# Seven gather groups per round instead of eight, with the eight experts kept in the round

## The chip, the cores and the metric

The kernel runs on one core of one Trainium2 chip. The metric is the device time of one execution in microseconds (us), taken as the median of several runs. One further execution was recorded by the hardware profiler; every row quoted below comes from that one. The engines are PE (TensorE matmul), PEld (TensorE weight load, which overlaps PE), DVE (VectorE), ACT (ScalarE), POOL (GpSimd) and SP (SyncE); a name with a q behind it (SPq, ACTq, POOLq) is that engine's instruction queue.

## What is computed

A graph layer is followed by a mixture-of-experts layer. `x` has 12,500 nodes of 256 features, and there are 200,000 edges sorted by destination. The destinations are drawn as 12500 * u^2, so that low node numbers have many more edges than high ones.

```python
def graph(feat, weight1, src, dst):
    agg = segment_sum(feat[src], dst, num_segments=12500)
    return relu((agg + feat) @ weight1)

def experts(tokens):                      # 8 experts, the best 2 of each token
    out = tokens
    for e in range(8):
        h = gelu(tokens @ w1[e] + b1[e])
        out = out + combine[:, e:e + 1] * (h @ w2[e] + b2[e])
    return out

x = x + graph(layernorm(x), weight1, src, dst)
x = x + experts(layernorm(x))
```

## The kernel before, in words

**Stages.** First the normalised rows of all nodes are written to a table in DRAM, each as a high and a low half in f16 (about the first 107 us). Then the main part runs, and at its end two units of expert work without gathers.

**Groups and rounds.** The edges are cut into 392 groups of 512 (`GROUP`), and the kernel goes through them from the highest destinations to the lowest. A round holds `SLOTS` = 8 groups, each with a slot of its own in SBUF; there are `ITERS` = 49 rounds. For each group POOL issues four indirect DMAs (line 361), each of which gathers 128 rows of the table by the indices that SP loaded (line 323). PE multiplies each of the four chunks with a one-hot matrix that DVE built (line 499) and adds the product to the sums of the current tile of 128 nodes (`sum_group`, line 753). Where a group reaches over the end of a tile, PE sums it once more for the next tile (four matmuls more), DVE takes the finished tile out of PSUM (`park_tile`, line 530), and SP stores it (line 276). There are 98 tiles.

**Units.** Two finished tiles are a pair. A unit (49, and a last one without a front) takes a pair through the graph product, the residual, the normalisation, the router and the eight experts. It has eight parts, one per expert: `part(m, u)` on PE holds `hidden` (12 matmuls, line 782) and `output` (12 matmuls, line 798) and, by `u`, the logits (835), the transposes of the sums (812, 816), the graph product (825), the transpose of the combine weights (864), the bias product (870) and the transposes of the normalised tokens (848). DVE has its own `part`: among others the split of the hidden values (602), the adding of the outputs (618), and the scaling and `normalize` (651) in part 6, which PE's part 7 waits for (`normed_ready`, line 844).

**Order.** On PE and DVE the order is written out: in a round in which a pair is ready, `walk(it, u)` (the summing of group `u`) stands ahead of `part(m, u)` for `u` from 0 to 7; in a round without a ready pair only the walks run. PE, DVE and SP each keep their own count of finished tiles.

**What ties the engines.** POOL waits ahead of a gather for its slot (`slot_free[u]`, line 369), which PE frees with the first matmul of the group after (`(u - 1) % SLOTS`, line 765), and for the indices (line 358). PE waits for the gathered rows (line 764). SP loads the indices of slot `u` for the next round once this round's rows are there (lines 322 to 324), and at the start of a round first issues the loads of the next unit (`next_unit`), behind a wait for DVE's `base_ready`. In the first round DVE also makes the low parts of the expert weights in eight pieces (`low_weights`, line 512), one behind each walk; PE waits for all eight ahead of its second round (line 883).

Of the kernel before, what the change touches and what calls it, by code (L numbers as in the profile page):

```python
# [38 lines left out]
NODES, EDGES, EXPERTS = 12500, 200000, 8  # L39
# [1 line left out]
ROWS = TILES * P  # L41
CHUNKS = 4
GROUP = CHUNKS * P
SLOTS = 8
ITERS = -(-EDGES // (GROUP * SLOTS))
GROUPS = ITERS * SLOTS
RING = 4
PAIRS = TILES // 2
UNITS = PAIRS + 1
D2, P2 = 2 * D, 2 * P  # L50
assert SLOTS == EXPERTS
LN_TILES = 7
LN_BATCHES = TILES // LN_TILES
LN_BUFFERS = 4
# [1 line left out]
MAXES = 2 * D  # L56
assert MAXES >= GROUPS + SLOTS
EPS = 1e-5
# [9 lines left out]
def build(nc, x, src, dst, group_max, gw, router_t, w1, b1, w2, b2, out):  # L68
# [7 lines left out]
    with ExitStack() as stack:  # L76
        def sbuf(name, cols, dtype=F32, parts=P):
            return stack.enter_context(nc.sbuf_tensor(name, [parts, cols], dtype))
# [24 lines left out]
        ones_col = sbuf("ones_col", 1)  # L103
        idx = sbuf("idx", SLOTS * CHUNKS, I32)
        onehot = sbuf("onehot", RING * CHUNKS * P, F16)
# [25 lines left out]

        rows = arena[:, 0:SLOTS * CHUNKS * D].bitcast(F16)
        at = SLOTS * CHUNKS * D
# [240 lines left out]
        def _(v):  # L374
# [119 lines left out]
            def one_hot(group, i):  # L494

                s = v.snap(step, min_val=0, max_val=GROUPS + TILES + 2)
                v.wait_ge(onehot_free, s + 1)
                at = (s & (RING - 1)) * (CHUNKS * P)
                v.scalar_tensor_tensor(  # L499
                    onehot[:, bass.ds(at, CHUNKS * P)].rearrange("p (c n) -> p c n", n=P),  # L500
                    node_wide[:, 0:P].unsqueeze(1).to_broadcast([P, CHUNKS, P]),
                    tile_base[:, bass.ds(i, 1)],
                    dst_f[:, bass.ds(group * CHUNKS, CHUNKS)].unsqueeze(2).to_broadcast([P, CHUNKS, P]),
                    ALU.add, ALU.is_equal).then_inc(onehot_ready, 1)
                v.reg_add(step, step, 1)

            def low_weights(u):

                raw, hi, lo = ((raw_w1, w1_hi, w1_lo), (raw_w2, w2_hi, w2_lo))[u // 4]
                at = slice(u % 4 * (WCOLS // 4), (u % 4 + 1) * (WCOLS // 4))  # L510
                v.wait_ge(w_hi, u // 4 + 1)
                v.tensor_tensor(lo[:, at], raw[:, at], hi[:, at].bitcast(F32), ALU.subtract).then_inc(w_lo, 1)

            def tile_value():
                return v.snap(tile, min_val=0, max_val=TILES)

            def prepare(group, u):


                one_hot(group, tile_value())  # L520
                with v.If(ends_left(u) > 0):
                    one_hot(group, v.snap(tile, min_val=0, max_val=TILES - 1) + 1)

            def park_tile():

                v.wait_ge(onehot_free, v.snap(used, min_val=1, max_val=GROUPS + TILES + 2) + RING)
                i = v.snap(tile, min_val=0, max_val=TILES - 1)
                v.wait_ge(in_dram, i * 16 + 16)
                at = (i & 1) * 512
                v.tensor_reduce(staged[:, bass.ds((i & 1) * D, D)],  # L530
                                sums[:, bass.ds(at, 2 * D)].rearrange("p (h d) -> p d h", h=2),
                                mybir.AxisListType.X, ALU.add).then_inc(parked, 1)
                v.reg_add(tile, tile, 1)
                v.reg_add(used, used, 1)

            def walk(it, u):

                v.reg_add(used, used, 1)
                with v.While(lambda: ends_left(u) > 0):
                    park_tile()  # L540
                    v.reg_sub(count[u], count[u], 1)
                    with v.If(ends_left(u) > 0):
                        one_hot(it * SLOTS + u, v.snap(tile, min_val=0, max_val=TILES - 1) + 1)
                if u == SLOTS - 1:
                    load_ends(it + 1)
                prepare(it * SLOTS + u + 1, (u + 1) % SLOTS)

            def walk_alone(group):

                v.reg_add(used, used, 1)  # L550
                with v.While(lambda: v.snap(here, min_val=0, max_val=TILES) > 0):
                    park_tile()
                    v.reg_sub(here, here, 1)
                    with v.If(v.snap(here, min_val=0, max_val=TILES) > 0):
                        one_hot(group, v.snap(tile, min_val=0, max_val=TILES - 1) + 1)
                v.reg_load(here, ends[0:1, bass.ds(group + 1, 1)])
                one_hot(group + 1, tile_value())
                with v.If(v.snap(here, min_val=0, max_val=TILES) > 0):
                    one_hot(group + 1, v.snap(tile, min_val=0, max_val=TILES - 1) + 1)
# [95 lines left out]
            def part(m, u, has_front=True):  # L655

                if u == 1:
                    read_logits(m)
                if u == 2:
                    combine_weights(m)  # L660
                if u == 3 and has_front:
                    residual(m)
                if u == 6 and has_front:
                    scale(m, range(9, SQRT_STEPS))
                    normalize(m)
                add_output(m, u)
                if u == 1:
                    top_experts(m)
                if u == 4:
                    if has_front:  # L670
                        scale(m, range(0, 5))
                if u == 5:
                    if has_front:
                        scale(m, range(5, 9))
                if u == EXPERTS - 1 and has_front:
                    v.wait_ge(tok_hi_ready, m + 1)
                    v.tensor_tensor(tok_lo[:, :], ps_t[:, :], tok_hi[:, :].bitcast(F32),
                                    ALU.subtract).then_inc(tok_lo_ready, 1)
                hid_low(m, u)
                if u == EXPERTS - 1 and has_front:  # L680
                    v.wait_ge(normed_ready, m + 1)
                    v.tensor_tensor(base[:, :], x1[:, :], normed, ALU.add).then_inc(base_ready, 1)
                if u == 5:
                    add_bias(m)

            def unit_value():
                return v.snap(unit, min_val=0, max_val=UNITS - 1)
# [4 lines left out]
            v.reg_mov(used, 0)  # L692
            load_ends(0)
            prepare(0, 0)
            for u in range(SLOTS):
                walk(0, u)
                low_weights(u)
            with nc.Fori(1, ITERS, engines=[v.engine], head_slot={v.engine: 0}) as it:
                v.reg_mov(limit, tile_value() >> 1)
                with v.If(v.snap(unit) < v.snap(limit)):  # L700
                    m = unit_value()
                    for u in range(SLOTS):
                        walk(it, u)
                        part(m, u)
                    v.reg_add(unit, unit, 1)
                with v.Else():
                    v.reg_mov(here, count[0])
                    with v.Fori(0, SLOTS) as u:
                        walk_alone(it * SLOTS + u)
                    load_ends(it + 1)  # L710
# [11 lines left out]
        def _(pe):  # L722
# [40 lines left out]
            def walk(it, u, first_round=False):  # L763
                pe.wait_ge(row_in[u], (it + 1) * (16 * CHUNKS))
                sum_group(u, False, None if first_round and u == 0 else (u - 1) % SLOTS)
                with pe.While(lambda: ends_left(u) > 0):
                    pe.reg_alu(bank, bank, 512, ALU.bitwise_xor)

                    pe.wait_ge(parked, pe.snap(tile1, min_val=1, max_val=TILES + 1))
                    sum_group(u, True)  # L770
                    pe.reg_add(tile1, tile1, 1)
                    pe.reg_sub(count[u], count[u], 1)
# [101 lines left out]
            def unit_value():  # L874
                return pe.snap(unit, min_val=0, max_val=UNITS - 1)
# [8 lines left out]
            with pe.Fori(1, ITERS) as it:  # L884

                pe.reg_mov(limit, (pe.snap(tile1, min_val=1, max_val=TILES + 1) - 1) >> 1)
                with pe.If(pe.snap(unit) < pe.snap(limit)):
                    m = unit_value()
                    for u in range(SLOTS):
                        walk(it, u)  # L890
                        part(m, u)
                    pe.reg_add(unit, unit, 1)
                with pe.Else():
                    for u in range(SLOTS):
                        walk(it, u)
                load_ends(it + 1)
# [123 lines left out]
```

## Time and profile before

| | |
|---|---|
| median of 3 runs | 2145.57 us (2144.79 to 2147.34) |
| profiled execution, its device time | 2152.03 us |
| its span, first to last instruction | 2150.2 us |
| PE busy | 1928.1 us (90%) |
| PEld busy | 1611.2 us (75%) |
| DVE busy | 1527.9 us (71%) |
| POOL busy | 1494.7 us in 1568 gathers |
| mean granted PE clock | 0.993 |

The profiled execution lies 6.5 us over the median. Of its span, 1.8 us lie outside. Matmuls are pipelined and their ends are modelled, so that PE's busy time counts overlapping ones as one; the spacing of their starts tells how fast PE really goes. POOL's busy time leaves out the 0.3 us in which it takes the next gather.

### The profile page before, as it was taken

The page shows a single profiled execution, that of the slowest core. Times are in us where ns is not written, and L with a number is a line of the kernel's source. Part 1 is how long each engine was busy: PE and PEld are TensorE (multiplying, and loading weights), DVE is VectorE, ACT ScalarE, POOL GpSimd, SP SyncE. Part 2 cuts the span into 40 slices and gives each one's busy share as a digit, 9 for nine tenths or more (in the row PEclk, how much of TensorE's full clock was granted, in tenths as well). Part 3 has the DMA queues.
Part 4 walks back from the last instruction along what each step waited for, and adds up shares of the span by engine and source line. Part 5 has one row for each costly group of instructions (what it writes and reads, how often), then busy time and mean ns, then how long its engine had stood idle before and what let it go on. Part 6 is the DMA issues. An engine that isn't in the chain of part 4 may idle for free.

```text
span 2150.2 us, 54622 instructions
## 1 busy us (share of the span) xinstructions
PE 1928.1 (90%) x13652; PEld 1611.2 (75%) x13653; DVE 1527.9 (71%) x4099; ACT 723.6 (34%) x1514; POOL 1495.6 (70%) x1577
## 2 busy tenths in 40 slices
PE   0049999999999999999999999999999999999999
PEld 0018888788878878878778778777878778788788
DVE  9847777777777777776776767676767666666666
ACT  6713333333233333333333333333333333333234
POOL 0077777777777777777777777777777777777750
PEclk9999999999999999999999999999999999999999
DMA  6664454454444544544444444444444444444430
GB/s 255 249 190 143 141 146 141 139 146 139 138 144 137 144 137 138 145 135 139 142 133 139 142 132 135 139 134 130 140 131 136 137 132 132 134 131 130 135 106 16
DMA packets 210008, 302.74 MB, mean 141 GB/s; under 512 B 88376, under 2 KB 155968, under 8 KB 209984
## 3 DMA queue, kind: packets, MB, share of 16 engines
q0 software_dynamic: 75264, 205.62, 33.3%
q1 hardware_dynamic: 118832, 70.63, 11.2%
q10 hardware_dynamic: 15888, 26.22, 3.4%
q8 instruction: 9, 0.15, 0.0%
q14 instruction: 15, 0.12, 0.0%
HBM read 263.27 MB, written 39.06 MB: 141 GB/s over the span
## 4 chain that ended last, share of the span: by engine, by line
POOL 67%; issue 25%; PE 3%; DVE 3%; POOLq 1%; ACT 1%; DMA 0%; DVEq 0%; ACTq 0%
POOL arena L361 67%; DVE stats L417 1%; POOLq L353 1%; PE ps_h_odd L782 1%; PE ps_y_odd L798 1%; PE ps_h_even L782 1%; PE ps_y_even L798 1%; ACT arena L917 0%; DVE ln_mv L430 0%; DVE ln_work L229 0%; DVE ln_work L228 0%; DVE ln_rstd L230 0%; POOLq L367 0%; DMA feature_table<-arena 0%; DVE arena L436 0%
## 5 line engine op out<-in xcount | busy, mean ns | idle before, releaser
L361 POOL DMA_INDIRECT arena<-feature_table,idx x1568 | 1494.7, 953 | 584.9 <-issue 477.7
L753 PE MATMUL sums<-arena,onehot 128*128 128x512 f16 x1960 | 507.9, 387 | 91.8 <-DMA arena<-feature_table,idx 65.3
L499 DVE SCALAR_TENSOR_TENSOR onehot<-node_wide,tile_base,dst_f 128x512 f32 x491 | 359.0, 748 | 113.3 <-issue 65.4
L753 PEld LDWEIGHTS sums<-arena,onehot 128*128 x1960 | 180.2, 98 | 285.2 <-issue 159.2
L957 ACT ACTIVATE ps_h_odd<-ps_h_odd,b_sb 128x256 f32<-128x256 f32 x400 | 162.3, 445 | 567.2 <-PE ps_h_odd L782 567.2
L957 ACT ACTIVATE ps_h_even<-ps_h_even,b_sb 128x256 f32<-128x256 f32 x400 | 162.5, 444 | 537.3 <-PE ps_h_even L782 537.3
L602 DVE TENSOR_TENSOR hid_lo<-ps_h_odd,hid_hi 128x512 fp32r<-128x512 f32 x200 | 138.1, 691 | 159.8 <-ACT hid_hi L962 157.9
L602 DVE TENSOR_TENSOR hid_lo<-ps_h_even,hid_hi 128x512 fp32r<-128x512 f32 x200 | 137.8, 689 | 109.3 <-ACT hid_hi L962 107.7
L782 PE MATMUL ps_h_even<-tok_hi,w_hi 128*128 128x256 f32 x800 | 192.3, 322 | 10.1 <-issue 8.0
L782 PE MATMUL ps_h_odd<-tok_hi,w_hi 128*128 128x256 f32 x800 | 190.9, 320 | 1.7 <-issue 1.7
L782 PEld LDWEIGHTS ps_h_even<-tok_hi,w_hi 128*128 128x128 f32 x800 | 132.6, 192 | 65.7 <-issue 50.2
L782 PE MATMUL ps_h_even<-tok_lo,w_hi 128*128 128x256 f32 x800 | 161.9, 284 | 0.0
L798 PE MATMUL ps_y_odd<-w_hi,hid_hi 128*128 128x256 f32 x804 | 160.9, 281 | 0.8 <-DVE hid_lo L602 0.8
L782 PE MATMUL ps_h_even<-tok_hi,w_lo 128*128 128x256 f32 x800 | 161.6, 283 | 0.0
L782 PE MATMUL ps_h_odd<-tok_lo,w_hi 128*128 128x256 f32 x800 | 160.8, 282 | 0.0
L798 PE MATMUL ps_y_odd<-w_hi,hid_lo 128*128 128x256 f32 x804 | 160.2, 280 | 0.0
L782 PE MATMUL ps_h_odd<-tok_hi,w_lo 128*128 128x256 f32 x800 | 160.1, 281 | 0.0
L798 PE MATMUL ps_y_odd<-w_lo,hid_hi 128*128 128x256 f32 x804 | 159.9, 280 | 0.0
L798 PE MATMUL ps_y_even<-w_hi,hid_hi 128*128 128x256 f32 x800 | 159.5, 281 | 0.0
L798 PE MATMUL ps_y_even<-w_hi,hid_lo 128*128 128x256 f32 x800 | 159.2, 280 | 0.0
L798 PE MATMUL ps_y_even<-w_lo,hid_hi 128*128 128x256 f32 x800 | 158.6, 279 | 0.0
L782 PEld LDWEIGHTS ps_h_odd<-tok_hi,w_hi 128*128 128x128 f32 x800 | 132.3, 190 | 29.0 <-issue 11.4
(127 smaller groups left out, 3355.8 us busy)
## 6 DMA issues: line engine op xcount, KB each, us to landing
arena<-feature_table,idx POOLq DMA_INDIRECT x1568
out<-acc_out ACTq DMA_DIRECT2D x51, 256.0 KB
arena<-in_x SPq DMA_DIRECT2D x14, 896.0 KB, 5.8
feature_table<-arena ACTq DMA_DIRECT2D x14, 896.0 KB, 3.9
edge_sums<-arena SPq DMA_DIRECT2D x98, 128.0 KB
self_rows<-feature_table SPq DMA_DIRECT2D x49, 256.0 KB
arena<-edge_sums SPq DMA_DIRECT2D x49, 256.0 KB
x<-in_x SPq DMA_DIRECT2D x49, 256.0 KB
```

Source lines behind the costliest of these rows:

```text
L353: pool.sem_inc(pool_passed, 1)
L361: pool.indirect_dma_start(rows[:, c * 2 * D:(c + 1) * 2 * D], None, table, bass.IndirectOffsetOnAxis(ap=idx[:, c:c + 1], axis=0)).then_inc ...
L417: ins = v.bn_stats(stats[:, 6 * t:6 * t + 6], ln_x[k][:, t * D:(t + 1) * D])
L499: v.scalar_tensor_tensor(onehot[:, bass.ds(at, CHUNKS * P)].rearrange("p (c n) -> p c n", n=P), node_wide[:, 0:P].unsqueeze(1).to_broadcas ...
L602: v.tensor_tensor(hid_lo[:, at], ps_h[e & 1][:, :], hid_hi[:, at].bitcast(F32), ALU.subtract).then_inc(hid_lo_ready, 1)
L753: mm = pe.matmul(sums[:, bass.ds(b, 2 * D)], onehot[:, bass.ds(a + j * P, P)], rows[:, c * 2 * D:(c + 1) * 2 * D], start=(first and j == 0 ...
L782: mm = pe.matmul(ps_h[e & 1][:, f * P2:(f + 1) * P2], w[:, wcol(e, k, f):wcol(e, k, f) + P], t[:, k * P2:(k + 1) * P2], start=(n == 0), st ...
L798: mm = pe.matmul(ps_y[e & 1][:, h * D:(h + 1) * D], t[:, at:at + P], w[:, wcol(e, k):wcol(e, k) + D], start=(n == 0), stop=(n == 3 * HALVE ...
L957: g = act.activation(ps_h[e & 1][:, f * P2:(f + 1) * P2], ps_h[e & 1][:, f * P2:(f + 1) * P2], ACT.Gelu, bias=b1_sb[:, e * HALVES + f:e * ...
```

## The change

`SLOTS` goes from 8 to 7. The groups stay 512 edges and remain 392 in number; they now make 56 rounds of 7. A unit keeps its eight parts in one round: in a round with a unit, walks 0 to 6 stand ahead of parts 0 to 6, and part 7 follows part 6 with no walk between. The low parts of the weights are still made in eight pieces, the eighth without a walk. The buffers for rows and indices shrink by one slot.

```diff
-SLOTS = 8
+SLOTS = 7
 ITERS = -(-EDGES // (GROUP * SLOTS))
 GROUPS = ITERS * SLOTS
...
-assert SLOTS == EXPERTS
+WEIGHT_PARTS = 8
...
-            for u in range(SLOTS):
-                walk(0, u)
+            for u in range(WEIGHT_PARTS):
+                if u < SLOTS:
+                    walk(0, u)
                 low_weights(u)
...
                 with v.If(v.snap(unit) < v.snap(limit)):
                     m = unit_value()
-                    for u in range(SLOTS):
-                        walk(it, u)
+                    for u in range(EXPERTS):
+                        if u < SLOTS:
+                            walk(it, u)
                         part(m, u)
...
                 with pe.If(pe.snap(unit) < pe.snap(limit)):
                     m = unit_value()
-                    for u in range(SLOTS):
-                        walk(it, u)
+                    for u in range(EXPERTS):
+                        if u < SLOTS:
+                            walk(it, u)
                         part(m, u)
```

## Rows read from the trace of the kernel before

**Rows 1.** The chain that ended last, share of the span by engine (the page)

```profile
POOL 67%; issue 25%; PE 3%; DVE 3%; POOLq 1%; ACT 1%; DMA 0%; DVEq 0%; ACTq 0%
```

**Rows 2.** Waits of all engines: who waited for whom, total us, times, longest

```profile
POOL arena L361 <- issue: 477.7, 1567, 0.3
POOL arena L361 <- DMA feature_table<-arena: 107.2, 1, 107.2
PE sums L753 <- DMA arena<-feature_table,idx: 65.3, 56, 10.2
```

**Rows 3.** Timeline of POOL: start us, us, what, idle before; first and last gather

```profile
108.74 1.10 POOL L361 DMA_INDIRECT arena<-feature_table,idx  x1 [107.22 <-DMA feature_table<-arena]
...
2080.22 0.95 POOL L361 DMA_INDIRECT arena<-feature_table,idx  x1 [0.30 <-issue]
```

**Rows 4.** Two stretches: PE, PEld, DVE, ACT, POOL busy (instructions), PE clock, DMA share, GB/s

```profile
205.00:524.54 319.54, 314.48 (x2240) 262.14 (x2241) 242.47 (x617) 103.14 (x224) 242.02 (x255) 1.00 0.50 142
2089.46:2118.73 29.27, 29.27 (x235) 28.15 (x235) 20.11 (x62) 12.86 (x29) 0.00 (x0) 1.00 0.12 36
```

**Rows 5.** Two stretches, line 753 alone: PE busy (matmuls), PEld busy, clock, DMA, GB/s

```profile
205.00:283.15 78.15, 22.57 (x92) 8.25 (x92) 1.00 0.51 145
205.00:524.54 319.54, 91.46 (x368) 33.18 (x368) 1.00 0.50 142
```

**Rows 6.** Timeline of PE: hidden(0) of three units (part 0's first matmuls)

```profile
163.52 0.99 PE L782 MATMUL ps_h_even<-tok_hi,w_hi 128*128 128x256 f32 x2
205.00 0.38 PE L782 MATMUL ps_h_even<-tok_hi,w_hi 128*128 128x256 f32 x1 [0.42 <-issue]
524.54 0.50 PE L782 MATMUL ps_h_even<-tok_hi,w_hi 128*128 128x256 f32 x2 [0.38 <-issue]
```

**Rows 7.** Waits of PE alone, from 205 to 524.5 us, the first of four entries

```profile
PE sums L753 <- issue: 1.9, 7, 0.3
```

**Rows 8.** Timeline of PE at the end, around the last groups

```profile
2083.23 1.03 PE L753 MATMUL sums<-arena,onehot 128*128 128x512 f16 x4 [0.92 <-DMA arena<-feature_table,idx]
2084.54 1.03 PE L753 MATMUL sums<-arena,onehot 128*128 128x512 f16 x4 [0.27 <-issue]
2085.98 0.63 PE L848 MATMUL ps_t<-ident,arena 128*128 128x128 f32 x4 [0.41 <-issue]
...
2089.46 0.50 PE L782 MATMUL ps_h_even<-tok_hi,w_hi 128*128 128x256 f32 x2
...
2096.16 0.39 PE L812 MATMUL ps_t<-ident,arena 128*128 128x128 f32 x2
```

**Rows 9.** Timeline of SP's queue behind the last walk, the load of the last sums

```profile
2088.93 0.40 SPq L288 DMA_DIRECT2D arena<-edge_sums  x1
```

**Rows 10.** Timelines of DVE (normalize) and of PE (walk 7, transposes), unit 1

```profile
237.07 0.74 DVE L651 TENSOR_SCALAR arena<-x,mv,rstd 128x256 f32<-128x256 f32 x2
...
237.38 1.90 PE L753 MATMUL sums<-arena,onehot 128*128 128x512 f16 x8
239.11 0.38 PE L848 MATMUL ps_t<-ident,arena 128*128 128x128 f32 x2
```

**Rows 11.** Timelines of DVE and PE ahead of the second round

```profile
157.04 1.40 DVE L499 SCALAR_TENSOR_TENSOR onehot<-node_wide,tile_base,dst_f 128x512 f32 x2
158.36 1.21 DVE L512 TENSOR_TENSOR w_lo<-arena,w_hi 128x1024 fp32r<-128x1024 f32 x1
160.48 3.59 PE L753 MATMUL sums<-arena,onehot 128*128 128x512 f16 x8 [3.29 <-DVE w_lo L512]
```

**Rows 12.** Two stretches, PE alone: PE busy (matmuls), clock, DMA share, GB/s

```profile
150.00:163.00 13.00, 8.17 (x22) 0.71 0.59 171
163.00:168.00 5.00, 5.00 (x33) 0.74 0.53 142
```

**Rows 13.** Two stretches, line 361 alone: POOL busy (gathers), clock, DMA share, GB/s

```profile
117.00:136.00 19.00, 14.43 (x16) 1.00 0.87 242
1000.00:1019.00 19.00, 14.42 (x16) 1.00 0.44 125
```

## The prediction

> **What bounds the kernel now.** I read the chain that ended last first: 67% of the span is the gather instruction of POOL and 25% is "issue", the 0.3 us that POOL takes between two gathers [rows 1]. Then the waits: from its first gather POOL waits for nothing at all, neither for a free slot nor for indices; the only entries are the table and the issue gaps [rows 2]. So the main part is one unbroken row of 1568 gathers, from 108.74 to 2080.22 + 0.95 = 2081.17 us [rows 3]: 1972.4 us, or 5.03 us per group of four. A round of eight takes 40.3 us. PE waits 65.3 us in all for gathered rows, in 56 pieces [rows 2]: it is not the bound, but it is near to being one. How near is the question of this change.
>
> For that I looked for a stretch in which PE runs unheld. From 205.00 to 524.54 us, eight rounds, each beginning with a unit's first hidden matmul [rows 6], PE waits for no gather: the waits of that stretch have four entries, all of them issue, of which the largest is 1.9 us [rows 7], and its idle time is 319.54 - 314.48 = 5.1 us [rows 4]. It is catching up with a late start. These 319.54 us are therefore PE's own need. A unit without any walk is also there: the stretch of one unit in the end part, 29.27 us, with PE busy all through [rows 4]. Taking eight of these off, 319.54 - 8 x 29.27 = 85.4 us stay for the 368 matmuls of line 753 [rows 5], which are 92 sums of four (64 walks and 28 tile ends): 0.928 us per sum. The first two rounds of them alone give 78.15 - 58.54 = 19.6 us for 23 sums [rows 5], 0.853 us. **PE's need of a round with a unit is 29.27 us plus 0.85 to 0.93 us per sum.** The sums between these two ends differ by tile ends that fall on slots with no other PE work ahead of them; further on tile ends are fewer, so I take 0.91.
>
> **What the change does to the rounds.** The number of gathers, groups, matmuls, tile ends and units stays as it is. What moves is where the units lie. I counted them from the input's sorted destinations, in blocks of 512: with seven groups a round the count of finished pairs is above the count of units from round 1 on up to round 48, so rounds 1 to 48 each hold a unit, and rounds 49 to 55 hold none (with the last pair unfinished until the last group). In rounds 1 to 48 there are 94 tile ends. The same count gives 48 units in rounds 1 to 48 for the kernel before, which are all its rounds but the first.
>
> POOL needs 7 x 5.03 = 35.2 us for a round. PE needs 29.27 + 0.91 x (7 + tile ends): 38.4 us with three ends, 37.5 with two, 35.6 with none. **PE is above POOL in every round with a unit**, and what it loses there cannot be made up: in the last seven rounds PE has 1 us of work per group and waits for POOL again. Before, the same unit was spread over 40.3 us of gathering, which covers it.
>
> **The sum, on the profiled execution's own time.**
> Start of unit 0: at 163.52 us before [rows 6]. The eighth walk of the first round is gone from DVE ahead of the last low part of the weights (its one-hots took 1.3 us to the start of that part) and the first walk of the second round has one sum less at its slow pace (3.59 us for eight matmuls) [rows 11]. Together some 2.5 us earlier: 161.0.
> Units 0 to 47: 48 x 29.27 + 0.91 x (336 + 94) = 1405.0 + 391.3 = 1796.3 us.
> Clock: at 163 to 168 us the granted clock is 0.74 [rows 12], about 1.1 us of loss, which stays.
> Part 7: its transposes wait for `normalize`. Before, walk 7 covers that: in unit 1 normalize is done at 237.81, 0.4 us behind the end of part 6 on PE, which is where the walk begins (237.38) [rows 10]. With no walk between, PE waits such a piece. In the end part, where no walks are, there is no wait. I take 0.15 us per unit, between 0 and 0.7: 7.2 us.
> So unit 48's place, had there been one, is at 161.0 + 1796.3 + 1.1 + 7.2 = 1965.6, and the first walk of round 49 begins some 0.9 us ahead of it. Its first matmul frees the slot of group 349 (a slot is free six groups later), so that POOL starts that gather at 1965.0, and has 43 groups left: 43 x 5.03 = 216.4, to 2181.4. **POOL's end is 100 us later than before**, by slots that PE frees late.
> End part: from POOL's last instruction to the last walk it takes 2083.23 - 2081.17 = 2.1 us [rows 3, 8]: 2183.5. Before, part 7 of unit 47 stood between the last walk and unit 48 (2085.98 to 2089.46, 3.5 us) [rows 8]; now it is done long before. But PE has waited through seven rounds. In the first round, with such gaps, the granted clock came to 0.71 and eight matmuls of a walk took 3.59 us instead of 1.90 [rows 10 to 12]. So the last walk (with its tile end) takes 3.9 us with issue, and unit 48 loses another 1.1 us. The sums of the last pair are needed by the transposes of part 1, 6.7 us behind the start of unit 48 before (2096.16) [rows 8]. The load that feeds them was issued 4.4 us behind the last walk's second piece [rows 8, 9], and is in time by a hair now; I take 0.3 us, at most 2. Then unit 48 and 49 and the rest as before, 2150.2 - 2089.46 = 60.7 us. Sum: 2183.5 + 3.9 + 0.3 + 1.1 + 60.7 = 2249.5 us of span, +99 us.
> The runs shown lie 4.6 us under the span of the profiled one (2145.57 against 2150.2), so the median should be 2245 us, +4.6%.
>
> **What is hidden.** SP loads the indices of a slot for the next round behind `next_unit`, which waits for `base_ready` of the unit before. PE now runs some six groups behind POOL, so this wait ends late against the gathers: about when PE begins walk 0. POOL needs these indices only once PE is at walk 1, more than 4 us later; and a late start of a gather there costs nothing while six groups are in store. In rounds 49 to 55 this wait is gone. DVE is busy 242 us of the 319.5 us [rows 4], 76%, and in a round of 37.5 us with one walk less it stays under 80%.
>
> GpSimd's rate could depend on how busy DVE is, which would let the last seven rounds go faster: but 16 gathers took 14.43 us of POOL while DVE did nothing (117 to 136 us) and 14.42 us in the middle [rows 13]. The Trainium skill (GPSIMD Engine Reference, Key points) says that the two share SBUF interfaces and that DVE instructions with two SBUF inputs contend with GpSimd. By that rule the quiet rounds would be shorter; the trace shows no such gain on a gather, and the sum takes none.
>
> **The rivals.**
> Gathers stay the bound (the other side: not slower). It decides at a PE round of 35.2 us. With 94 ends in 48 rounds a sum would have to cost (35.2 - 29.27) / 8.96 = 0.66 us, and at that or below POOL never waits. Then the end is the last gather at its old place and a shorter end part: 2150.2 - 3.5 + 3.4 = 2150, so 2145 us as a median. For it speaks that PEld is busy only 82% of the stretch (262.14 of 319.54) [rows 4]; against it that PE, with no wait for data, still took 39.9 us a round there. The Trainium skill (Perfetto Trace Analysis, Identifying the Most-Contended Engine) judges the room on TensorE by the share of weight loads and not by matmul busy time. By that rule there are 18% of room, and a round of seven would fit. The spacing of PE's rounds in this trace speaks against it. Chance 6%.
> A cheaper PE: 0.853 us per sum and no wait in part 7. 161.0 + 1405.0 + 366.8 + 1.1 = 1933.9, 31.7 us less than above: 2218 of span, 2213 us. For it: the two clean rounds. Chance 17%.
> A dearer round: part 7 waits 0.7 us or more, since DVE now follows PE without the slack that gather waits gave it, and each sum costs 0.93. 48 x 0.55 + 430 x 0.02 = 35 us more: 2284 of span, 2280 us. For it: normalize is behind part 6 already in the early rounds [rows 10]; against it: it catches up as tile ends get fewer. Chance 12%.
>
> **How the numbers follow.** My forecast, 2245 us, has 62%; not the bound 6%; cheaper 17%; dearer 12%; 3% for something else that makes it faster. The forecast's own spread is some 15 us either way. The range reaches to most of the cheaper and the dearer case: 2208 to 2275 us. A measurement of this kernel can tell 0.2% (4 us) from no change. Slower by more than that: 91%; within: 6%; faster: 3%.
>
> **What would show it.** Right: POOL waits of about 100 us in all for PE (line 753, the slots), none of them behind round 48; from round 2 to round 48 PE waits for no gather; rounds of 36 to 39 us, shorter as tile ends get fewer; from some 1965 us on a stretch of 7 rounds in which PE is busy a third or less; PE's wait ahead of line 848 below 0.5 us. Wrong: a POOL without waits, or rounds of 35.2 us; a unit in one of the rounds 49 to 55; a wait of POOL for indices.

## The result and the profile after

The changed kernel takes 2373.91 us (median of 4 runs, 2372.46 to 2376.21), the kernel before 2145.18 us in the same comparison. The ratio is 1.1065, with a 95% interval from 1.1051 to 1.1078. It is slower, as forecast, but by 229 us and not by 100: the forecast was 2245 us, its range ended at 2275. The profiled execution has a span of 2373.3 us, against 2249.5 us in the sum.

The page of the changed kernel, its first part and the chain that ended last:

```profile
PE 1962.2 (83%) x13652; PEld 1627.8 (69%) x13653; DVE 1531.3 (65%) x4099; ACT 723.4 (30%) x1514; POOL 1486.2 (63%) x1577
...
PEclk9999999999999999999999999999999999975559
...
PE 67%; issue 12%; POOL 6%; DVE 6%; DVEq 4%; ACT 3%; DMA 1%; POOLq 0%; SPq 0%; ACTq 0%
```

The work is the same: as many matmuls, gathers and DVE instructions as before. The chain has changed its owner: POOL had 67% of it [rows 1], now PE has. DVEq, DVE's instruction queue, has 4% where it had nothing. In the last slices the clock is at half.

The waits of the changed kernel, all engines (who waited for whom, total us, times, longest):

```profile
POOL arena L361 <- issue: 476.1, 1459, 1.8
...
POOL arena L361 <- PE sums L755: 235.3, 106, 5.4
...
PE ps_t L850 <- DVE arena L651: 70.9, 48, 2.1
```

Against [rows 2] the second line is new: POOL waits 235 us for slots that PE frees. The third is the surprise: in each of 48 units PE waits for `normalize` (the transposes are line 850 now), 1.5 us in the mean, where the sum had 0.15.

Timeline of PE: hidden(0) of the second unit, of the last unit of a round, and of unit 48; and POOL's last gather:

```profile
208.86 0.38 PE L784 MATMUL ps_h_even<-tok_hi,w_hi 128*128 128x256 f32 x1 [0.41 <-issue]
...
2053.11 0.38 PE L784 MATMUL ps_h_even<-tok_hi,w_hi 128*128 128x256 f32 x1
...
2312.62 0.38 PE L784 MATMUL ps_h_even<-tok_hi,w_hi 128*128 128x256 f32 x1 [1.00 <-issue]
```

```profile
2305.16 0.95 POOL L361 DMA_INDIRECT arena<-feature_table,idx  x1 [0.30 <-issue]
```

From 208.86 to 2053.11 there are 46 rounds: 40.09 us each. The sum had 29.27 + 0.91 x 8.93 = 37.4 us, or 37.5 with part 7's wait. So a round of seven groups takes as long as a round of eight did (40.1 us). These 2.6 us, 48 times over, are some 124 us, about the whole miss (2373.3 - 2249.5 = 123.8). Where they lie, one round shows. DVE ahead of and in part 6, then PE from part 7 to the next round:

```profile
1018.43 0.68 DVE L626 TENSOR_TENSOR acc<-acc,ps_t 128x512 f32<-128x512 f32 x1
1020.53 1.41 DVE L499 SCALAR_TENSOR_TENSOR onehot<-node_wide,tile_base,dst_f 128x512 f32 x2 [1.43 <-issue]
1021.86 0.15 DVE L228 TENSOR_TENSOR work<-rstd 128x2 f32<-128x2 f32 x1
...
1022.44 0.74 DVE L651 TENSOR_SCALAR arena<-x,mv,rstd 128x256 f32<-128x256 f32 x2
```

```profile
1023.23 0.66 PE L850 MATMUL ps_t<-ident,arena 128*128 128x128 f32 x4 [1.87 <-DVE arena L651]
...
1028.10 1.04 PE L755 MATMUL sums<-arena,onehot 128*128 128x512 f16 x4
```

DVE stands idle for 1.43 us ahead of the one-hots, and only behind both comes `normalize`, for which PE waits 1.87 us. In the kernel before, one-hots stood at this place too (those of slot 7), but without the idle time, as in its unit 1:

```profile
234.58 0.68 DVE L626 TENSOR_TENSOR acc<-acc,ps_t 128x512 f32<-128x512 f32 x1
235.17 1.40 DVE L499 SCALAR_TENSOR_TENSOR onehot<-node_wide,tile_base,dst_f 128x512 f32 x2
236.49 0.15 DVE L228 TENSOR_TENSOR work<-rstd 128x2 f32<-128x2 f32 x1
```

So what is new ahead of `normalize` is the idle time. In it DVE's sequencer runs the load of the tile-end counts of the next round (`load_ends`, line 208). Its durations (ns, min/median/max), of the kernel before and of the changed one:

```profile
L208 DVEq TENSOR_LOAD <-ends x50: 594/598/855, 110.5 to 2085.5; - x50
```

```profile
L208 DVEq TENSOR_LOAD <-ends x57: 1036/1636/1744, 110.5 to 2312.8; - x57
L208 PEldq TENSOR_LOAD <-ends x57: 1065/1702/1727, 110.7 to 2310.9; - x57
```

And a third effect, which only some rounds have: PE's stretches behind that wait (PE busy, granted clock, DMA share, GB/s):

```profile
1024.44:1028.10 3.66, 3.66 (x20) 0.53 0.25 72
1028.10:1036.00 7.90, 7.31 (x52) 1.00 0.41 117
```

Behind the wait the granted clock falls to 0.53, near its lower level of 1.2 GHz, for 3.7 us. From the transposes to the end of part 7 it takes 1028.10 - 1023.23 = 4.9 us instead of 3.5 [rows 8]. An earlier round has a longer wait, and the clock behind it stays at full:

```profile
366.63 0.66 PE L850 MATMUL ps_t<-ident,arena 128*128 128x128 f32 x4 [2.05 <-DVE arena L651]
371.52 0.82 PE L755 MATMUL sums<-arena,onehot 128*128 128x512 f16 x3 [1.39 <-issue]
```

```profile
366.63:370.14 3.51, 3.50 (x28) 1.00 0.26 75
```

The second line shows a fourth effect: PE stands idle for 1.39 us ahead of the first walk of the next round, where its own sequencer runs the longer load. All 46 rounds together, in the changed kernel (PE busy, clock, DMA share, GB/s; then the two largest of PE's idle entries in that stretch):

```profile
208.86:2053.11 1844.25, 1718.36 (x12409) 0.99 0.43 125
```

```profile
PE ps_t L850 <- DVE arena L651: 67.5, 46, 2.0
PE sums L755 <- issue: 49.5, 59, 1.4
```

The granted clock of the 46 rounds is 0.99 in the mean, so that the fall in the round shown is no rule: the lower clock takes some 18 us of the stretch (an estimate, 1% of 1844.25 us), while 67.5 and 49.5 us are idle time.

So there were two edits in the change that its diff shows only indirectly, both through the name `SLOTS`. `walk` on DVE has the line `if u == SLOTS - 1: load_ends(it + 1)` with the one-hots of the next round behind it. Before, it ran in walk 7, behind part 6 and so behind `normalize`. Now it runs in walk 6, ahead of part 6; the next round's one-hots come there in place of those of slot 7, and the load comes on top. And `load_ends` loads seven counts from a multiple of seven, instead of eight from a multiple of eight.

### The profile page after: what moved, and what is told of

It is laid out like the page before. It is cut to its first block, busy times and chain, and to the rows that moved or that the text cites. A ratio compares the mean times of both kernels' runs of the same rounds, so it can differ in the third digit from the quotient of the medians.

```text
span 2373.3 us, 55011 instructions
## 1 busy us (share of the span) xinstructions
PE 1962.2 (83%) x13652; PEld 1627.8 (69%) x13653; DVE 1531.3 (65%) x4099; ACT 723.4 (30%) x1514; POOL 1486.2 (63%) x1577
## 4 chain that ended last, share of the span: by engine, by line
PE 67%; issue 12%; POOL 6%; DVE 6%; DVEq 4%; ACT 3%; DMA 1%; POOLq 0%; SPq 0%; ACTq 0%
PE sums L755 15%; PE ps_h_odd L784 12%; PE ps_h_even L784 10%; PE ps_y_even L800 9%; PE ps_y_odd L800 9%; POOL arena L361 6%; PE ps_t L827 4%; PE ps_t L872 2%; PE ps_t L814 2%; DVEq L208 2%; PE ps_t L837 2%; ACT ps_h_odd L960 2%; PE ps_t L850 1%; ACT hid_hi L965 1%; DMA arena<-in_w 1%
## 5 line engine op out<-in xcount | busy, mean ns | idle before, releaser
L755 PE MATMUL sums<-arena,onehot 128*128 128x512 f16 x1960 | 536.7, 406 | 217.4 <-DMA arena<-feature_table,idx 138.9
L800 PE MATMUL ps_y_even<-w_lo,hid_hi 128*128 128x256 f32 x800 | 161.0, 283 | 0.0
L530 DVE TENSOR_REDUCE arena<-sums x98 | 67.7, 691 | 135.9 <-PE sums L755 130.6
```

The lines of the kernel that those rows point to most:

```text
L530: v.tensor_reduce(staged[:, bass.ds((i & 1) * D, D)], sums[:, bass.ds(at, 2 * D)].rearrange("p (h d) -> p d h", h=2), mybir.AxisListType.X ...
L755: mm = pe.matmul(sums[:, bass.ds(b, 2 * D)], onehot[:, bass.ds(a + j * P, P)], rows[:, c * 2 * D:(c + 1) * 2 * D], start=(first and j == 0 ...
L800: mm = pe.matmul(ps_y[e & 1][:, h * D:(h + 1) * D], t[:, at:at + P], w[:, wcol(e, k):wcol(e, k) + D], start=(n == 0), stop=(n == 3 * HALVE ...
```

## The experiments

Theory A: these two set the miss (DVE's order ahead of `normalize`, and the longer load), with the clock behind the wait; what the prediction priced is what stays without them. Rival B: the ring of seven slots. Rival C: the missing walk between parts 6 and 7 itself.

**1. DVE's order.** Load and one-hots of the next round go back behind part 6. Walk 6 then makes no one-hots at all, so that ahead of `normalize` DVE has one set less than in the kernel of eight.

```diff
-                if u == SLOTS - 1:
-                    load_ends(it + 1)
-                prepare(it * SLOTS + u + 1, (u + 1) % SLOTS)
+                if u < SLOTS - 1:
+                    prepare(it * SLOTS + u + 1, u + 1)
+
+            def next_round(it):
+                load_ends(it + 1)
+                prepare((it + 1) * SLOTS, 0)
...
+                        if u == SLOTS:
+                            next_round(it)
                         part(m, u)
```

> This is the changed kernel with DVE's load of the next round's counts and the one-hots of the next round's first group put back behind part 6, where they stood in the kernel of eight. Theory A (these steps, now ahead of normalize, hold up PE's part 7 by some 1.9 us per unit, and the clock falls behind that wait, for another 1.5 us): the wait of PE for line 651 nearly goes, the unit rounds shorten by 2 to 2.8 us, the time falls by 95 to 135 us, to 2240 to 2280 us. What remains of the longer count load (1.6 us instead of 0.6) stands at the loop's end on PE. Rival B (the ring of seven slots is the cause: POOL and PE hold each other up through the slots): no change, 2374 us within 10. Rival C (the missing walk between parts 6 and 7 leaves part 7 without cover whatever DVE does): a wait of over 1 us stays ahead of the transposes and the time stays over 2320 us.

Measured: 2278.4 us, ratio 1.0624 (1.0606 to 1.0641). 95.5 us of the loss are gone, with not one instruction fewer. Rivals B and C, as they were put, fall: PE has no wait for line 651 left. That the missing walk lets the load show, which a walk would cover in part, is not excluded by this, and the kernel doesn't tell the load's share from that of the one-hots. All of PE's waits in its 46 rounds (206.20 to 1958.03 us):

```profile
PE sums L762 <- issue: 31.9, 51, 1.1
PE sums L762 <- DVE onehot L499: 15.0, 14, 1.1
PE ps_h_even L791 <- issue: 7.1, 19, 0.4
```

Its rounds take 38.08 us in the mean.

**2. The layout of the counts, in three kernels that were spoiled.** Each engine loads eight counts from a multiple of eight again; the host repeats the next round's first group as an eighth column, so that its count is zero. The branch of DVE for rounds without a unit got a second copy of its walk, for the step from one round's columns to the next. One kernel has this alone, one has it with the order of 1, and one also leaves the unit out of every eighth round.

```diff
-                engine.reg_load(count, ends[0:1, bass.ds(it * SLOTS, SLOTS)])
+                engine.reg_load(count, ends[0:1, bass.ds(it * 8, 8)])
...
-                    with v.Fori(0, SLOTS) as u:
-                        walk_alone(it * SLOTS + u)
+                    with v.Fori(0, SLOTS - 1) as u:
+                        walk_alone(it * SLOTS + u, it * 8 + u + 1)
+                    walk_alone(it * SLOTS + SLOTS - 1, (it + 1) * 8)
```

> This is the changed kernel with the counts of tile ends laid out eight to a round, so that each engine again loads eight counts from a multiple of eight; the order on DVE stays as changed. Theory A: the count load takes 0.6 us again instead of 1.04 or 1.64, PE's wait for normalize falls from 1.9 to about 0.9 us, and the clock falls less often or not at all; 1.0 to 2.6 us per unit round, the time comes to 2250 to 2325 us. Rival D (the order alone matters, the load is hidden): within 10 us of 2374. Rival B (slots): no change either.

> Both repairs at once: DVE's order as in the kernel of eight, and eight counts to a round. Theory A: what is left is what the prediction priced, PE's own need of a round with a unit above the 35.2 us of seven gathers (37.5 us on average in its sum) and seven rounds of gathers alone at the end: 2225 to 2255 us. Rival B: still over 2300 us. If PE's need was overrated too, and gathers bound the rounds, 2145 to 2160 us.

> Both repairs, and the seven rounds without a unit are spread: rounds 7, 15, 23 and so on to 55 run no unit, all others do. The work is the same. Theory A2 (the rest of the loss is that PE is over the gathers' pace in 48 rounds and far under it in seven that stand at the end, where nothing can be made up): PE falls behind by some 15 us in seven rounds, which six groups of slots hold, and catches up in the eighth, so the gathers run unbroken again and the time comes to 2140 to 2160 us, that of the kernel of eight. Rival B (seven slots are too few for any schedule): POOL still waits for slots, and the time stays over 2200 us.

Measured: 2416.14 us, 2387.69 us and 2352.7 us. None is what theory A said. The second and the third do lie over the bounds that rival B named (2300 and 2200 us), but DVE's timeline around the start of a round in the second shows another cause:

```profile
1701.58 0.68 DVE L685 TENSOR_TENSOR base<-x,arena 128x512 f32<-128x512 f32 x1
1706.31 0.69 DVE L530 TENSOR_REDUCE arena<-sums  x1 [4.05 <-issue]
```

The same place in kernel 1, where these two stand back to back:

```profile
1661.35 0.68 DVE L685 TENSOR_TENSOR base<-x,arena 128x512 f32<-128x512 f32 x1
1661.97 0.69 DVE L530 TENSOR_REDUCE arena<-sums  x1
```

4.05 us in which DVE waits for nothing. In the records of its sequencer the loop's closing branch ends at 1701.6 and the next instruction comes 3.5 us later, in every round; in kernel 1 and in the kernel before it comes after 0.3 us. In the built program the loop is 404 instructions long, in kernel 1 it is 371, in the kernel before 402. These three kernels carry a cost of their own and say nothing of the layout.

**3. The same without the second copy.** The index of the next count is computed (`it * 8 + u + 1 + ((u + 2) >> 3)`), which leaves DVE's loop at 372 instructions.

> As e3_both (DVE's order of the kernel of eight and eight counts to a round), but without the second copy of the walk in DVE's branch of rounds without a unit, so that DVE's loop stays as long as in the changed kernel. Theory F (what spoiled e2_aligned to e4_spread was that copy: with the loop 404 instructions long instead of 371, DVE's sequencer got nothing for 3.5 us behind each taken back branch): the back branch costs 0.3 us again, and the time comes to 2240 to 2265 us, under the 2278 us of e1_order by what the shorter loads save at the loop's end. Rival G (the layout of eight counts is bad in itself): 2380 us again.

> As e2_aligned (eight counts to a round, order on DVE as in the change), again without the second copy. Theory A with F: the load ahead of normalize takes 0.6 us instead of 1.04 or 1.64, PE's wait for line 651 falls from some 1.3 us to 0.5 or less, and the time comes to 2280 to 2320 us, between the change (2374 us) and e1_order (2278 us). Rival D (only the order matters): 2365 us or more.

Measured: with the order of 1, 2230.21 us, ratio 1.0397 (1.0379 to 1.0414), 10 us below what was expected; the layout alone, 2282.58 us, ratio 1.0643. Theory F holds for the copy: the 157 us between 2387.69 and 2230.21 us come from the second copy alone (between the two kernels with the layout alone it is 134 us), and with these times rival B is gone too. That the length in itself is what costs is not shown, since the kernel of eight has 402 instructions and no such gap. Theory A holds for both halves. The load is back at its old length in the first of them:

```profile
L208 DVEq TENSOR_LOAD <-ends x57: 595/603/859, 110.5 to 2168.2; - x57
L208 PEldq TENSOR_LOAD <-ends x57: 587/592/778, 110.7 to 2166.1; - x57
```

and in the layout alone PE's wait for `normalize` is down to 28.6 us of 70.9, 0.6 us per unit where 0.5 or less was expected:

```profile
PE ps_t L850 <- DVE arena L651: 28.6, 48, 1.1
```

Order alone gives 95.5 us, layout alone 91.3, both 143.7 us: they shorten the same wait, so that they don't add.

Hidden(0) of the second and of the last unit in a round, with both repairs:

```profile
202.44 0.38 PE L791 MATMUL ps_h_even<-tok_hi,w_hi 128*128 128x256 f32 x1 [0.44 <-issue]
...
1910.08 0.38 PE L791 MATMUL ps_h_even<-tok_hi,w_hi 128*128 128x256 f32 x1
```

46 rounds in 1707.64 us, 37.12 us each. The sum of the prediction had 37.4 for PE's need of a round with a unit. PE's waits in these 46 rounds are the two that follow, and no other:

```profile
PE ps_h_even L791 <- issue: 7.5, 20, 0.4
PE sums L762 <- issue: 5.2, 19, 0.3
```

This is the change without its two side effects, and the loss that it leaves, 85 us, is that of the prediction's mechanism (100 us in the sum).

**4. Is PE the bound in these rounds?** POOL gathers only two of the four chunks of each group, and PE multiplies those two twice. Half of the gathered rows are left out of the sums. Once on the kernel of seven with both repairs, once on the kernel of eight.

```diff
-                for j in range(CHUNKS):
+                for j in range(CHUNKS // 2):
                     c = u * CHUNKS + j
                     pool.indirect_dma_start(
...
-                    c = u * CHUNKS + j
+                    c = u * CHUNKS + j % 2
                     mm = pe.matmul(sums[:, bass.ds(b, 2 * D)], onehot[:, bass.ds(a + j * P, P)],
```

> This is e5_order_aligned with two gathers per group instead of four; PE multiplies the first two chunks of rows twice, so that its number of matmuls stays, and half of the gathered rows are left out of the sums. It takes the gathers off the path. Theory A (with both repairs PE's own need sets every round with a unit, and gathers only the last seven): rounds 1 to 48 stay at 37.1 us within 0.5, and the stretch behind them, 43 groups at 5.03 us, falls to PE's own pace, some 3.2 us per group, as in the rounds without a unit of e7_spread (22.7 us each): about 75 us less, 2145 to 2170 us. Rival K (gathers hold PE up in the unit rounds too): these rounds fall by more than 1 us each and the time below 2110 us.

> This is the kernel of eight (before) with the same edit: two gathers per group, the same matmuls. Theory A (before, the gathers set the rounds at 40.1 us, and PE's own need is 29.27 us plus 0.91 us for each of 9.9 sums, 38.3 us): rounds of 38.0 to 39.0 us, the time falls by 50 to 100 us, to 2045 to 2095 us. If PE itself had set the pace already, the time would stay within 10 us of 2145 us.

Measured: 2123.2 us for seven, 2042.63 us for eight. The same two units as in 3, with half the gathers (seven, then eight groups a round):

```profile
198.91 0.38 PE L791 MATMUL ps_h_even<-tok_hi,w_hi 128*128 128x256 f32 x1 [0.46 <-issue]
...
1907.20 0.38 PE L791 MATMUL ps_h_even<-tok_hi,w_hi 128*128 128x256 f32 x1
```

```profile
199.66 0.38 PE L782 MATMUL ps_h_even<-tok_hi,w_hi 128*128 128x256 f32 x1 [0.41 <-issue]
...
1942.47 0.38 PE L782 MATMUL ps_h_even<-tok_hi,w_hi 128*128 128x256 f32 x1
```

With seven groups the rounds take 1708.29 / 46 = 37.14 us: half of the gathers gone, and nothing gained in them. PE is the bound there. Of the gain (107 us) 103 lie behind round 48, the rest ahead of the second unit, and it is larger than expected: the rounds without a unit take 16.7 us here, not 22.7. That is not PE's own pace, as POOL gathers nearly unbroken there; from 1944 to 2055 us it waits for PE only this much:

```profile
POOL arena L361 <- PE sums L762: 6.1, 12, 1.7
```

With eight groups the rounds fall from 40.1 to 1742.81 / 46 = 37.89 us, so that there the gathers were the bound, and PE's own need is 37.9 us, just under the 38.0 to 39.0 expected; the sum's prices give 29.27 + 0.91 x 9.93 = 38.3. The eight rounds that the prediction took for unheld end here at

```profile
514.41 0.50 PE L782 MATMUL ps_h_even<-tok_hi,w_hi 128*128 128x256 f32 x2 [0.39 <-issue]
```

so that they take 514.41 - 199.66 = 314.75 us and not 319.54: that stretch was not all PE's own need, though no wait for a gather is recorded in it.

**5. The rounds without a unit, spread.** Both repairs, and rounds 7, 15 and so on to 55 run no unit (a counter on PE, DVE and SP; DVE's is shown).

```diff
                 v.reg_mov(limit, tile_value() >> 1)
+                v.reg_add(turn, turn, 1)
+                with v.If(v.snap(turn) == 7):
+                    v.reg_mov(limit, 0)
+                with v.If(v.snap(turn) == 8):
+                    v.reg_mov(turn, 0)
```

> As e4_spread (both repairs, and rounds 7, 15, 23 and so on to 55 run no unit, all others do), again without the second copy. Theory A2 (what is left after both repairs comes from PE being over the gathers' pace in 48 rounds and far under it in the last seven, where nothing can be made up): the gathers run unbroken, 2140 to 2160 us. Rival B (seven slots are too few for any schedule): POOL waits for slots, over 2200 us.

Measured: 2194.59 us, ratio 1.023 (1.0213 to 1.0247). Spreading gives back 36 of the 85 us, not all, and the time is neither theory A2's (2140 to 2160) nor rival B's (over 2200). The place of the empty rounds is thus a part of the loss, but the guess that one of them lets PE catch up was too good. A pair of rounds around an empty one, hidden(0) to hidden(0):

```profile
1239.72 0.38 PE L805 MATMUL ps_h_even<-tok_hi,w_hi 128*128 128x256 f32 x1
...
1300.15 0.38 PE L805 MATMUL ps_h_even<-tok_hi,w_hi 128*128 128x256 f32 x1 [0.34 <-issue]
```

60.4 us (the mean of the seven is 60.3), of which a round with a unit takes 37.6: the empty one takes 22.7 us and not the 8 or so of its matmuls. PE waits there for one-hots, and the granted clock is 0.70 in the empty round shown (1277.45 to 1300.15 us). PE's waits for them in the whole kernel:

```profile
PE sums L776 <- DVE onehot L506: 77.3, 50, 9.4
```

Seven rounds of 37.6 and one of 22.7 are 35.8 us in the mean, still over the 35.2 us of seven gather groups. So PE, in the empty rounds together with the one-hots of DVE, stays the bound over the whole main part, if only just. Nothing here beats the kernel of eight.

**6. The load alone, where it is covered.** The kernel of eight, with the counts one column further.

```diff
-                engine.reg_load(count, ends[0:1, bass.ds(it * SLOTS, SLOTS)])
+                engine.reg_load(count, ends[0:1, bass.ds(it * SLOTS + 1, SLOTS)])
```

> The kernel of eight, unchanged but for one thing: the counts of tile ends lie one column further, so that each load of eight counts begins at a multiple of eight plus one. Theory H (the load is slow because it does not begin at a multiple of four): 1.0 us or more instead of 0.6 on each engine. On DVE it stands behind normalize there and ahead of a part that waits for PE anyway, and PE has slack, so that the time stays within 5 us of before. Rival I (the number seven makes the load slow, not where it begins): the load stays at 0.6 us. Rival J (a longer load costs wherever it stands): 20 us or more over before.

Measured: 2146.22 us, ratio 1.0004 (0.9995 to 1.0014): no difference. The load itself tripled, on all three engines:

```profile
L208 DVEq TENSOR_LOAD <-ends x50: 1841/1852/2334, 110.4 to 2079.0; - x50
L208 PEldq TENSOR_LOAD <-ends x50: 1931/1938/2398, 110.7 to 2081.0; - x50
```

Theory H holds and I falls: where the load begins makes it slow, not the number seven alone. The number counts too: in the changed kernel the seven counts that begin at a multiple of eight take 1.04 us, eight from there 0.60. J falls too: 1.1 to 1.3 us more per round on each of three engines cost nothing here. PE had slack for it: in this kernel it waits 25.0 us for gathers, where it waited 65.3 [rows 2], and its idle time for "issue" ahead of the sums is 70.1 us:

```profile
PE sums L753 <- issue: 70.1, 65, 1.8
PE sums L753 <- DMA arena<-feature_table,idx: 25.0, 13, 10.2
```

On DVE the load stands behind `normalize`.

## Why the prediction missed

- **The bound before: right.** Gathers set the rounds of eight; with half of them gone the rounds fall from 40.1 to 37.9 us.
- **PE's need of a round: right within 1%.** 0.91 us per sum gave 37.4 us, the repaired kernel has 37.12 and with half the gathers 37.14. By these a sum costs (37.12 - 29.27) / 8.93 = 0.88 us, between the sum's 0.91 and the 0.853 of the cheaper rival. The upper price, 0.928, came from the stretch that was 4.8 us longer than PE's need; 0.03 us for each of 430 sums are 13 of the 15 us by which the repaired kernel lies under the forecast. Unit 0 starts at 161.15 us in the repaired kernel (161.0 in the sum), at 163.41 in the changed one. The forecast's direction and its mechanism (PE over the gathers' 35.2 us in 48 rounds, seven rounds at the end that give nothing back) are what is left once the side effects are gone: 2230 us against 2245.
- **Part 7: wrong, and this is the step that failed.** The sum had "0.15 us per unit, between 0 and 0.7". It measured 1.5 us of recorded wait per unit in the changed kernel. The bounds were read from where `normalize` lies against PE in the kernel before [rows 10]. But there the load of the counts still stands behind `normalize`. The condition `u == SLOTS - 1` moves it to walk 6, ahead of it, and the one-hots of the next round with it, in place of those of slot 7. The prediction followed what the diff writes out, and not what hangs on the changed constant. Moving both behind part 6 is worth 95.5 us; shortening the load and leaving it in front takes 0.9 of the 1.5 us.
- **A price that was missing: the load.** The prediction has no term for `load_ends`. It takes 1.04 or 1.64 us instead of 0.60, on DVE in front of `normalize`, on PE at the end of the round, where it is on the path of an engine that has no slack. On top of the order it costs 48 us (2278.4 to 2230.2 us).
- **The clock: half seen.** The sum priced it at the start and at the end, and not inside the rounds. There it is a small part: 1.4 us in the round shown, but 0.99 in the mean of the 46 rounds. At the end, where 1.1 us were put down for unit 48, none showed: from its hidden(0) to the end it is 2373.3 - 2312.62 = 60.7 us, as before. In between the granted clock was at 0.53 for 200 us, at no cost, since POOL waits for nothing but its issue gaps from 2095 us to its last gather:

```profile
2100.00:2300.00 200.00, 77.65 (x172) 0.53 0.38 106
```

- **The end part: right.** From POOL's end (2306.1) to unit 48 it took 6.5 us (6.3 in the sum). POOL's end is 225 us later than before, and POOL's waits for slots are 235 us: the loss is passed on through the slots, as forecast, at twice the size.
- **The rivals.** "Gathers stay the bound" needed a sum of 0.66 us and fell. Its 18% of room came from the share of weight loads: PEld was busy 82% in the stretch [rows 4]. In the kernels with half the gathers it was busy 86% (seven groups) and 85% (eight), and PE was the bound. The Trainium skill (Perfetto Trace Analysis, Identifying the Most-Contended Engine) judges TensorE's headroom by MFU or by the busy share of weight loads. By the second it had room there, and the measured rounds had none. The "cheaper PE" had 17%: its price per sum was 0.03 us too low, and its part 7 without a wait is what the repaired kernel has. The "dearer round" named part 7's wait as the way in which it could go wrong, at 0.7 us where 1.5 were measured, and gave it 12%. Its reason was DVE's lost slack; it did not name the load.

How the 2.97 us per round between the changed kernel (40.09) and the repaired one (37.12) divide, the 46 rounds show. All in us; the mean granted clock is 0.99, 1.00 and 1.00:

| 46 rounds | changed | kernel 1 | repaired |
|---|---|---|---|
| length | 1844.25 | 1751.83 | 1707.64 |
| PE busy | 1718.36 | 1696.20 | 1693.55 |
| PE waits for `normalize` | 67.5 | 0 | 0 |
| PE waits for one-hots | 0 | 15.0 | 0 |
| "issue" ahead of the sums | 49.5 | 31.9 | 5.2 |

Of the 137 us between the first and the last, 67.5 are the wait for `normalize`, 44 are "issue" ahead of the sums, which shrinks with the load, and 25 are PE busy for longer with the same matmuls. Not settled is how much of these 25 the lower clock takes: with the layout alone PE is busy for 1705.22 us in its 46 rounds, 11.7 more than in the repaired kernel, and its clock is 1.00 there.

## What to carry to other kernels

When a loop constant changes, look up every condition and index that uses it, and follow on each engine which instructions change their place, not only how many there are: 95 us went when instructions were only moved. A position ahead of a step that another engine waits for was dear here. A load three times as long cost nothing in the kernel of eight, where it stands behind that step on DVE and where PE has slack. Where a second engine is close behind the one that bounds (here 37.9 of 40.1 us per round), price a change of balance by the engine's own need in an unwaited stretch; that worked here within 1%, although eight of the rounds taken for unheld were not quite so (319.54 us against 314.75).

## What the runs showed of the hardware

- The load of counts into a sequencer's registers takes 0.60 us for eight that begin at a multiple of eight, 1.04 us for seven from a multiple of four (those of eight included), 1.64 us for seven from elsewhere, and 1.85 us for eight from one past a multiple of eight (DVE's times; PE's are within 0.1 us, SP's up to 0.2 us shorter).
- A DVE loop of 404 instructions had 3.5 us behind each taken back branch, where one of 371, one of 372 and one of 402 had 0.3 us. Together with what it holds up that was 157 us. The jump into the branch for rounds without a unit had such a gap in the loop of 404 too, 3.2 to 3.6 us, seven times. Length and place were not told apart: the loop of 402 also begins 30 instructions further on in its program than the one of 404.
- A wait of 1.87 us of PE in an otherwise busy stretch was followed by a granted clock of 0.53 for 3.7 us; a wait of 2.05 us in an earlier round of the same kernel was followed by a clock of 1.00, and the 46 rounds, with 1.5 us of such wait each in the mean, have a clock of 0.99.
